# Spectral filtering on sums and differences over frequencies f and f + 64: bfloat16 filter builds and 16-column applications in a two-layer metaformer kernel

## The chip, the cores and the metric

The kernel runs on one core of one Trainium2 chip. The metric is the device time of one execution in microseconds (us), as the median of several runs. The engines are TensorE (PE, with its weight loads shown apart as PEld), VectorE (DVE), ScalarE (ACT), GpSimd (POOL) and SyncE (SP), which here only issues transfers (SPq in the rows).

## The reference, cut to what matters

The network has two layers. Layer 0 is a Mamba block and a mixture of experts; layer 1 is four convolution sweeps and, last, a spectral filter over the 4096 tokens of each of 4 images with 128 channels. Only the last part is touched:

```python
def _stu_conv(phi, u, n):                        # phi (4096, K=16), u (b, 4096, d=128), n = 8192
    sgn = jnp.where(jnp.arange(sl) % 2 == 0, 1.0, -1.0)
    Vf = jnp.fft.rfft(phi, n=n, axis=0)
    Uf_p = jnp.fft.rfft(u, n=n, axis=1)
    Uf_m = jnp.fft.rfft(u * sgn[None, :, None], n=n, axis=1)
    U_plus = jnp.fft.irfft(Vf[None, :, :, None] * Uf_p[:, :, None, :], n=n, axis=1)[:, :sl]
    U_minus = jnp.fft.irfft(Vf[None, :, :, None] * Uf_m[:, :, None, :], n=n, axis=1)[:, :sl]
    return (U_plus, U_minus * sgn[None, :, None, None])
...
s = sigma ** 0.25
out = jnp.einsum('btkd,k,kde->bte', U_plus, s, Mpp)
out = out + jnp.einsum('btkd,k,kde->bte', U_minus, s, Mpm)
```

In the frequency domain the two sums are one matrix product: at each frequency the 128 input channels go through a 128 x 128 complex matrix, which is a weighted sum of 32 matrices (16 filters, plus and minus) with the filters' transforms at that frequency as weights. The minus filters are the plus filters seen from the other half of the spectrum.

## The kernel before, in words

The program is a chain of stages, each closed before the next begins. Four of them matter here.

**filters** (L1402) transforms the filters phi to their values at 32 x 128 frequencies (32 outer, FREQS, and 128 inner) and stores them to DRAM as `phi_hat`, 96 rows to a frequency: 32 weights twice as rounded float32r and once as the rest that rounding left.

**matrices** (L1544) sums the four branches' matrices into `m_stack`, 96 rows of 128 x 128 float32r in SBUF: per tile of 512 columns PE multiplies, ACT copies out of PSUM, DVE subtracts.

**spectral** (L1610) is a loop over the 32 outer frequencies i. Each turn has two halves h of 64 inner frequencies, and each half 16 groups c of 8 output channels. For group c PE makes 8 *builds* (L1789): output channel by output channel it multiplies `m_stack` (96 rows, 128 columns, stationary) by `phi` (96 rows, 128 moving columns: 64 frequencies, real and imaginary). The result lands in `g_bank`, which has two halves; ACT copies even groups to `g` (L1825) and DVE odd ones (L1808). Groups are taken in pairs: after the builds of c and c + 1, PE *applies* (L1753) the matrices that the half before made: for each of 8 frequencies a product with 8 stationary columns (4 images, real and imaginary) and 128 moving float32 columns, in real and imaginary part, four frequencies side by side in four column groups of the array. A float32 matmul shows as two records, so the 16 applications of a pair are x32. Once per half, in the pair of groups 2 and 3, `forward` (L1764, L1765) transforms the next inputs and DVE copies them to `x` (`copy_x`, L1835, L1837). In half 1, in the pairs of groups 4 and 8, `backward` (L1775, L1776) transforms finished outputs back and DVE copies them to `z` (L1844). ACT copies the applied `y_bank` to `y` (L1817, 8 times a turn). SP moves `y` to DRAM (L1684, 16 transfers a turn), loads it again transposed as `y_t` (L1693) for `backward`, and loads the next `phi`, `a`, `fwd` and `inv`. Waits on counting semaphores order all of it; each engine's instructions stand in program order.

**inverse** (L1866) transforms the 32 outer frequencies back.

Of the kernel before, what the change touches and what calls it, by code (L numbers as in the profile page):

```python
# [11 lines left out]
F32 = mybir.dt.float32  # L12
# [1389 lines left out]
def filters_stage(nc, tag, w, phi_dram):  # L1402

    with ExitStack() as ctx:
# [17 lines left out]
        @block.sync  # L1426
        def _(sp):
            sp.dma_start(taps[:], w["phi"]).then_inc(loaded, 16)
            sp.dma_start(table[:], w["forward"].rearrange("f t k n -> t f k n")).then_inc(tables_loaded, 16)
            sp.wait_ge(split, FREQS)  # L1430
            sp.dma_start(phi_dram.rearrange("f q n -> q f n"), out[:].bitcast(F32)).then_inc(stored, 16)
            sp.wait_ge(stored, 16)

        @block.tensor
        def _(pe):
# [5 lines left out]
            pe.wait_ge(spread, 6)  # L1441
            for f in range(FREQS):
                if f >= 4:
                    pe.wait_ge(split, f - 3)
                dst = bank[0:3 * QS, f % 4, 0:256]
                nc.tensor.matmul(dst, inner[:, 2 * f], table[:, f, 1:3], start=True, stop=False)
                nc.tensor.matmul(dst, inner[:, 2 * f + 1], table[:, f, 0:2], start=False, stop=True).then_inc(made, 1)

        @block.scalar
        def _(act):  # L1450
            for f in range(FREQS):
                act.wait_ge(made, f + 1)
                nc.scalar.activation(out[:, f], bank[0:3 * QS, f % 4, 0:256], ACT.Copy).then_inc(rounded, 1)

        @block.vector
        def _(dve):
            dve.wait_ge(transformed, 1)
            by_plane = blocks_bank[:].rearrange("t k p -> t p k")
            for copy in range(3):
                nc.vector.tensor_copy(inner[:, :, QS * copy:QS * copy + FILTERS], by_plane).then_inc(spread, 1)  # L1460
                nc.vector.tensor_scalar(inner[:, :, QS * copy + FILTERS:QS * (copy + 1)], by_plane,
                                        w["alternate"][:, 0:1], None, ALU.mult).then_inc(spread, 1)
            low = slice(2 * QS, 3 * QS)
            for f in range(FREQS):
                dve.wait_ge(rounded, f + 1)
                nc.vector.tensor_tensor(out[low, f], bank[low, f % 4, 0:256], out[low, f].bitcast(F32),
                                        ALU.subtract).then_inc(split, 1)
# [76 lines left out]
def matrices_stage(nc, tag, w, m_stack):  # L1544

    CHUNK = 4 * NT  # L1550
    CHUNKS = C * C // CHUNK
    with ExitStack() as ctx:
        s = Scope(nc, ctx, tag)
        raw = s.sb("raw", [C, 2, CHUNK])
        of_branch = s.sb("of_branch", [C, 4])
        factor = s.sb("factor", [C, 1])
        combine = s.sb("combine", [C, 3 * QS])
        bank = s.ps("bank", [C, 4, NT])
# [4 lines left out]
        split = s.sem("split")  # L1563
        block = ctx.enter_context(nc.Block())
        flat = m_stack[:].rearrange("q e d -> q (e d)")
        TILES = CHUNK // NT

        @block.sync
        def _(sp):
            for c in range(CHUNKS):  # L1570
                if c >= 2:
                    sp.wait_ge(combined, TILES * (c - 1))
# [3 lines left out]
        def _(pe):  # L1576
            pe.wait_ge(step, 4)
            for c in range(CHUNKS):
                pe.wait_ge(loaded[c % 2], 16 * (c // 2 + 1))
                for t in range(TILES):  # L1580
                    if c:
                        pe.wait_ge(split, TILES * (c - 1) + t + 1)
                    nc.tensor.matmul(bank[0:3 * QS, t], combine[:], raw[:, c % 2, NT * t:NT * (t + 1)],
                                     start=True, stop=True).then_inc(combined, 1)

        @block.scalar
        def _(act):
            for n in range(CHUNKS * TILES):
                act.wait_ge(combined, n + 1)
                nc.scalar.activation(flat[:, NT * n:NT * (n + 1)], bank[0:3 * QS, n % TILES],  # L1590
                                     ACT.Copy).then_inc(rounded, 1)

        @block.vector
        def _(dve):

# [7 lines left out]
            for n in range(CHUNKS * TILES):  # L1603
                dve.wait_ge(rounded, n + 1)
                cols = slice(NT * n, NT * (n + 1))
                nc.vector.tensor_tensor(flat[0:QS, cols], bank[0:QS, n % TILES], flat[0:QS, cols].bitcast(F32),
                                        ALU.subtract).then_inc(split, 1)


def spectral_stage(nc, tag, w, m_stack, phi_dram, uhat_dram, y_dram, yhat_dram):  # L1610

# [15 lines left out]
    PARTS = 2 * IMG  # L1627
    with ExitStack() as ctx:
        s = Scope(nc, ctx, tag)
        g = s.sb("g", [C, 2, 2, HALF, C])  # L1630
        phi = s.sb("phi", [3 * QS, 2, 2, HALF], F32R)
        a = s.sb("a", [C, PARTS, C])
# [4 lines left out]
        y_t = s.sb("y_t", [C, PARTS, C])  # L1637
        z = s.sb("z", [C, 2, IMG, C])
        g_bank = s.ps("g_bank", [C, 2, BUILD, 2, HALF])
        y_bank = s.ps("y_bank", [C, 2, 4, C])  # L1640
        x_bank = s.ps("x_bank", [C, IMG, 2, HALF])
# [16 lines left out]
        z_stored = s.sem("z_stored")  # L1658
        zeroed = s.sem("zeroed")
# [4 lines left out]
        def _(sp):  # L1664
            def load_phi(i, n, h, first=False):
# [3 lines left out]
                src = phi_dram[bass.ds(i, 1)].rearrange("o q (r f) -> (o q) r f", r=2)[:, :, HALF * h:HALF * (h + 1)]  # L1669
                sp.dma_start(phi[:, h].bitcast(F32), src).then_inc(phi_loaded[h], 16)  # L1670
# [7 lines left out]
            def move_y(i, n, k, half):  # L1678
# [460 lines left out]
```

## Time and profile before

| | before |
|---|---|
| median of 3 runs | 8792.8 us (8792.09 to 8801.96) |
| profiled execution, its own time | 8794.78 us |
| its span, first to last instruction | 8792.9 us |
| filters (6717.9 to 6764.3 of the span) | 46.4 us |
| matrices (6849.3 to 6884.7) | 35.4 us |
| spectral loop (6908.2 to 8644.0) | 1735.8 us |

The span holds everything between the first and the last instruction; the profiled execution's own time is 1.9 us longer. A "pair" below is one step of the spectral loop: 16 builds and 16 applications; a turn has 16 pairs. In the rows a PE line's second number runs from the first start to the last end of the group, ends included, so neighbouring groups overlap and a step is read from start to start.

### The profile page before, as it was taken

How to read it: one execution, taken by the hardware profiler on the slowest of the kernel's cores; microseconds unless marked ns; L12 is line 12 of the kernel's file. 1: busy time of each engine (PE TensorE's matmuls, PEld its weight loads, DVE VectorE, ACT ScalarE, POOL GpSimd, SP SyncE). 2: the span in 40 equal slices, each digit the busy share in tenths (PEclk: the TensorE clock that was granted, in tenths of full speed). 3: DMA queues.
4: the chain of work that ended last, by engine and by line, in shares of the span. 5: the costliest groups of instructions: out<-in, count | busy, mean ns of one | idle time of the engine just before them, and what ended most of it. 6: DMA issues, size and time to landing. Idle time of an engine off the chain costs nothing. (4 is left out here: it accounts for less than half of the span.)

```text
span 8792.9 us, 158809 instructions
## 1 busy us (share of the span) xinstructions
PE 7002.5 (80%) x54781; PEld 4747.5 (54%) x54798; DVE 5196.1 (59%) x6101; ACT 4582.5 (52%) x7879; POOL 3484.8 (40%) x2280
## 2 busy tenths in 40 slices
PE   5677777666667777677776898999976899999997
PEld 2333333333333333333333445999953688888884
DVE  4777777777777777777776685111143444444443
ACT  4777777776777777777765212333321333333331
POOL 1777777777777777777775000000000000000000
PEclk8989999999999998889988999999998899999998
DMA  1111111111111111111111000000005311111116
GB/s 59 37 40 39 41 39 37 37 37 37 37 37 37 37 36 37 37 40 40 39 40 63 5 0 11 0 0 0 0 4 193 111 47 48 47 47 48 50 47 175
DMA packets 292176, 376.46 MB, mean 43 GB/s; under 512 B 59104, under 2 KB 190944, under 8 KB 287648
## 3 DMA queue, kind: packets, MB, share of 16 engines
q1 hardware_dynamic: 291776, 371.64, 13.6%
q8 instruction: 188, 3.08, 0.1%
q14 instruction: 212, 1.74, 0.1%
HBM read 257.70 MB, written 113.77 MB: 42 GB/s over the span
## 5 line engine op out<-in xcount | busy, mean ns | idle before, releaser
L699 DVE TENSOR_TENSOR_SCAN mamba_h<-mamba_decay,mamba_carry,mamba_inject 128x512 f32<-128x512 f32 x2048 | 2513.0, 1264 | 715.7 <-PE mamba_inject L421 473.6
L802 POOL TENSOR_TENSOR mamba_h<-mamba_h,mamba_c_rep 128x1024 f32<-128x1024 f32 x1024 | 2473.6, 2416 | 80.2
L421 PE MATMUL mamba_inject<-sb_ident,mamba_prod 128*128 128x128 f32 x8200 | 1371.1, 298 | 976.0 <-DVE mamba_h L699 876.1
L421 PEld LDWEIGHTS mamba_inject<-sb_ident,mamba_prod 128*128 128x128 f32 x8200 | 1008.3, 151 | 1979.7 <-DVE mamba_h L699 1381.1
L595 ACT ACTIVATE mamba_decay<-mamba_dt_rep,sb_a_log 128x512 f32<-128x512 f32 x2052 | 1438.5, 713 | 815.8 <-DVE mamba_h L699 813.4
L1808 DVE COPY spectral_g<-spectral_g_bank 128x1024 f32<-128x1024 f32 x512 | 627.2, 1225 | 920.2 <-PE spectral_g_bank L1789 920.2
L1789 PE MATMUL spectral_g_bank<-spectral_phi,m_stack 96*128 96x128 f32 x8192 | 1028.8, 279 | 24.9 <-DMA spectral_phi<-phi_hat 24.9
L1789 PEld LDWEIGHTS spectral_g_bank<-spectral_phi,m_stack 96*128 96x128 f32 x8192 | 956.2, 192 | 137.5 <-issue 137.5
L1164 PE MATMUL sweep_bank<-sweep_run,sb_sweep 128*128 128x128 f32 x9000 | 1008.7, 274 | 16.5 <-DVE sweep_run L1181 16.5
L1164 PEld LDWEIGHTS sweep_bank<-sweep_run,sb_sweep 128*128 128x128 f32 x9000 | 1007.9, 191 | 17.3 <-DVE sweep_run L1181 17.3
L587 ACT ACTIVATE mamba_prod<-mamba_dtu_t,mamba_b_t 128x256 f32<-128x256 f32 x2056 | 966.6, 494 | 0.0
L1825 ACT ACTIVATE spectral_g<-spectral_g_bank 128x1024 f32<-128x1024 f32 x512 | 524.4, 1024 | 728.8 <-PE spectral_g_bank L1789 728.8
L794 POOL TENSOR_TENSOR mamba_carry<-mamba_h,mamba_zero 128x2 f32<-128x2 f32 x1024 | 477.8, 467 | 1043.0 <-DVE mamba_h L699 1038.2
L689 DVE TENSOR_TENSOR mamba_prod<-mamba_dtu_t,mamba_b_t 128x1024 f32<-128x1024 f32 x514 | 823.5, 1602 | 3.7 <-ACT mamba_dtu_t L577 3.7
L1188 DVE TENSOR_TENSOR sweep_run<-sweep_part,wide 128x128 f32<-128x128 f32 x500 | 168.7, 337 | 843.1 <-ACT sweep_part L1200 843.1
L431 PE MATMUL mamba_y_bank<-mamba_h,sb_sum_sel 128*32 128x512 f32 x4104 | 562.6, 621 | 0.0
L1753 PE MATMUL spectral_y_bank<-spectral_g,spectral_x 128*8 128x128 f32 x16640 | 551.4, 273 | 2.2 <-issue 2.1
L368 PE MATMUL mamba_front<-mamba_x_in,sb_conv_w 128*128 128x512 f32 x1056 | 504.8, 601 | 34.5 <-ACT mamba_x_in L520 34.5
L1753 PEld LDWEIGHTS spectral_y_bank<-spectral_g,spectral_x 128*8 128x8 f32 x16640 | 402.4, 89 | 60.0 <-issue 24.4
L1203 ACT ACTIVATE wide<-sweep_run 128x128 f32 x500 | 183.3, 367 | 343.8 <-DVE sweep_run L1188 343.8
L1200 ACT ACTIVATE sweep_part<-sweep_bank,sb_sweep_b 128x128 f32<-128x128 f32 x500 | 183.9, 368 | 319.2 <-PE sweep_bank L1164 319.2
L1817 ACT ACTIVATE spectral_y<-spectral_y_bank 128x512 f32<-128x512 f32 x260 | 155.2, 597 | 360.5 <-PE spectral_y_bank L1753 360.5
(250 smaller groups left out, 7361.0 us busy)
## 6 DMA issues: line engine op xcount, KB each, us to landing
mamba_dt_rep<-dt_kept SPq DMA_DIRECT2D x2080, 64.0 KB, 1.9
dt_kept<-mamba_dt SPq DMA_DIRECT2D x65, 512.0 KB, 2.8
spectral_y_t<-y_within SPq DMA_DIRECT2D x33, 512.0 KB, 3.3
yhat<-spectral_z SPq DMA_DIRECT2D x33, 512.0 KB, 3.9
y_within<-spectral_y SPq DMA_DIRECT2D x520, 32.0 KB
uhat<-forward_out SPq DMA_DIRECT2D x8, 2048.0 KB, 7.6
spectral_a<-uhat SPq DMA_DIRECT2D x32, 512.0 KB, 3.9
inverse_rows<-yhat SPq DMA_DIRECT2D x8, 2048.0 KB, 11.7
```

The costliest lines, as they stand in the source:

```text
L421: mm = nc.tensor.transpose(inject[:, n % 3, C * t:C * (t + 1)], prod[:, j % 2, t, k].rearrange("p n c -> p (n c)"), consts["ident"][:])
L431: mm = nc.tensor.matmul(y_bank[32 * k:32 * (k + 1), half], w["sum_sel"][:], h[:, PARTS * (b % 3) + k], start=(j == 0), stop=(j == QUADS - ...
L587: nc.scalar.activation(prod[:, j % 2, t, :, part], dtu_by_32[:, t], ACT.Identity, scale=b_t[:, q % 2, t, n:n + 1]).then_inc(prod_act, 1)
L595: nc.scalar.activation(decay[:, n % DECAYS], dt_rep[:, k], ACT.Exp, scale=neg_a[:, n:n + 1]).then_inc(decayed, 1)
L689: nc.vector.tensor_tensor(prod[:, j % 2, :, :, part], dtu_by_32, factor, ALU.mult).then_inc(prod_dve, 1)
L699: nc.vector.tensor_tensor_scan(h[:, PARTS * (b % 3) + k], decay[:, n % DECAYS], inject[:, n % 3], carry[:, v, n:n + 1], ALU.mult, ALU.add) ...
L802: nc.gpsimd.tensor_tensor(h[:, at:at + 2], h[:, at:at + 2], c_rep[:, j].unsqueeze(1).to_broadcast([C, 2, NT]), ALU.mult).then_inc(weighed, 1)
L1164: mm = nc.tensor.matmul(bank[:, g, 0:G * SIDE], w["sweep"][:, k, j], run[:, slot, g * G:(g + 1) * G, j:j + SIDE], start=(j == 0), stop=(j ...
L1753: mm = nc.tensor.matmul(y_bank[32 * tile:32 * tile + PARTS, c // 4 % 2, c % 4], x[:, half, f, first:first + PARTS], g[:, half, part, f], s ...
L1789: mm = nc.tensor.matmul(g_bank[:, c % 2, e], m_stack[:, BUILD * c + e], phi[:, h], start=True, stop=True)
L1808: copy(g[:, h, :, :, BUILD * c:BUILD * (c + 1)].rearrange("d r f e -> d (r f) e"), g_bank[:, c % 2].rearrange("d e r f -> d (r f) e")).the ...
L1825: copy_g(act, lambda out, src: nc.scalar.activation(out, src, ACT.Copy), n, h, c, g_act)
```

## The change

Instead of 32 weights (plus and minus) at each of 128 frequencies, the builds take the 16 plus filters at 64 frequencies and two stacks of matrices, sum (half 0) and difference (half 1). The products of a sum and of a difference give the outputs at f and f + 64 after one addition and one subtraction. So in each half the applied input has 16 stationary columns (4 images, real and imaginary, f and f + 64) and the two halves' results are joined: ACT copies one half's result to `y` (`keep_y`), DVE adds the other half's with a sign (`add_y`). The number of builds and of applications stays the same. Precision is kept with six products of bfloat16 parts instead of three of float32r, so the 96 rows of a build are 6 terms of 16 filters in bfloat16. The matrices and the filters are therefore split in three bfloat16 parts each, in longer steps of 2048 columns for the matrices. `x` has one buffer where it had two; `forward` moves in half 0 to the pair of group 10, and `backward` to the pairs of 8 and 12.

```diff
+TERMS = ((0, 0), (0, 1), (1, 0), (1, 1), (0, 2), (2, 0))
...
-            sp.dma_start(phi_dram.rearrange("f q n -> q f n"), out[:].bitcast(F32)).then_inc(stored, 16)
+                for term in range(len(TERMS)):
+                    if TERMS[term][1] == part:
+                        for j in range(4):
+                            for h in range(2):
+                                rows = slice(32 * j + FILTERS * h, 32 * j + FILTERS * (h + 1))
+                                sp.dma_start(by_frequency[j, h, FILTERS * term:FILTERS * (term + 1)],
+                                             parts[rows, part].rearrange("k b (a n) -> k (b a) n", n=128)
+                                             ).then_inc(stored, 16)
...
+                act.wait_ge(combined, n + 1)
+                if n >= 2:
+                    act.wait_ge(lowered, 2 * n - 2)
+                nc.scalar.activation(high[0:ROWS, h], bank[0:ROWS, h], ACT.Copy).then_inc(rounded, 1)
+                act.wait_ge(lowered, 2 * n + 1)
+                nc.scalar.activation(high[0:ROWS, h], rest[0:ROWS, h], ACT.Copy).then_inc(rounded, 1)
...
+                dve.wait_ge(rounded, 2 * n + 1)
+                nc.vector.scalar_tensor_tensor(out=rest[0:ROWS, h], in0=high[0:ROWS, h], scalar=w["less"][0:ROWS, 0:1],
+                                               in1=bank[0:ROWS, h].rearrange("q t n -> q (t n)"), op0=ALU.mult,
+                                               op1=ALU.add).then_inc(lowered, 1)
+                dve.wait_ge(rounded, 2 * n + 2)
+                nc.vector.scalar_tensor_tensor(out=flat[:, h, cols], in0=high[0:ROWS, h],
+                                               scalar=w["less"][0:ROWS, 1:2], in1=rest[0:ROWS, h], op0=ALU.mult,
+                                               op1=ALU.add).then_inc(lowered, 1)
...
-        phi = s.sb("phi", [3 * QS, 2, 2, HALF], F32R)
+        phi = s.sb("phi", [len(TERMS) * FILTERS, 2, 2 * HALF], BF16)
-        x = s.sb("x", [C, 2, HALF, 3 * IMG])
+        x = s.sb("x", [C, HALF, 6 * IMG])
...
-                        mm = nc.tensor.matmul(y_bank[32 * tile:32 * tile + PARTS, c // 4 % 2, c % 4],
-                                              x[:, half, f, first:first + PARTS], g[:, half, part, f],
+                        mm = nc.tensor.matmul(y_bank[32 * tile:32 * tile + ROWS, c // 4 % 2, c % 4],
+                                              x[:, f, first:first + ROWS], g[:, half, part, f],
...
-                                mm = nc.tensor.matmul(g_bank[:, c % 2, e], m_stack[:, BUILD * c + e], phi[:, h],
+                                mm = nc.tensor.matmul(g_bank[:, c % 2, e], m_stack[:, h, BUILD * c + e], phi[:, h],
...
-                        if pair == 2:
-                            forward(i, n, h)
-                        if h == 1 and pair in (4, 8):
-                            backward(i, pair // 8)
+                        if pair == (2 if h else 10):
+                            forward(i, h)
+                        if h == 1 and pair in (8, 12):
+                            backward(i, pair // 12)
...
+                        if h == 1 and c % 4 == 2:
+                            keep_y(i, c // 4)
...
+            def add_y(i, j):
+                dve.wait_ge(applied, 2 * GROUPS * i + (4 * j + 20))
+                dve.wait_ge(y_kept, 4 * i + (j + 1))
+                rows = y[:, j // 2, 4 * (j % 2):4 * (j % 2) + 4]
+                nc.vector.scalar_tensor_tensor(out=rows, in0=y_bank[:, j % 2], scalar=sign[:, 0:1], in1=rows,
+                                               op0=ALU.mult, op1=ALU.add).then_inc(y_added, 1)
...
-            for buffer in (g[:, 1], x[:], y_t[:], y_bank[:]):
+            for buffer in (g[:, 1], x[:], y_t[:], y[:], y_bank[:]):
...
+                        if h == 0 and c % 4 == 3:
+                            add_y(i, c // 4)
+                        if c == (3 if h else 11):
+                            copy_x(i, h)
+                        if h == 1 and c in (9, 13):
+                            copy_z(i, c // 13)
```

Three places show what moves on the engines that wait or are waited for. The first is DVE in half 0 of the spectral loop, at groups 1 to 5 before: a copy of `g`, `copy_x` behind group 3, and the next copies.

```order
L1808 COPY spectral_g<-spectral_g_bank 128x128x8
L1834 REGISTER_ALU
L1835 COPY spectral_x<-spectral_x_bank 128x64x8
L1837 TENSOR_SCALAR spectral_x<-spectral_x_bank 128x64x4
L1807 REGISTER_ALU
```

And DVE in half 0 now, at groups 11 to 15:

```order
L1827 COPY spectral_g<-spectral_g_bank 128x128x8
L1861 REGISTER_ALU
L1862 REGISTER_ALU
L1864 SCALAR_TENSOR_TENSOR spectral_y<-spectral_y_bank,spectral_sign,spectral_y 128x512
L1851 REGISTER_ALU
L1854 COPY spectral_x<-spectral_x_bank 128x32x16
L1856 TENSOR_SCALAR spectral_x<-spectral_x_bank 128x32x8
L1826 REGISTER_ALU
L1827 COPY spectral_g<-spectral_g_bank 128x128x8 x2
```

Between the copy of group 11 and that of group 13 there now stand `add_y` and then `copy_x`; before, `copy_x` stood alone behind group 3.

The second is DVE in the matrices stage, before:

```order
L1598 TENSOR_REDUCE matrices_factor<-matrices_of_branch 128x1
L1600 TENSOR_TENSOR matrices_factor<-matrices_factor,sb_sigma 128x1
L1602 TENSOR_SCALAR matrices_combine<-sb_filter_of,matrices_factor 128x96
L1606 TENSOR_TENSOR m_stack<-matrices_bank,m_stack 32x512 x32
L1552 UNCONDITIONAL_BRANCH
```

and now, where the two last rows stand 16 times in turn:

```order
L1618 TENSOR_REDUCE matrices_factor<-matrices_of_branch 128x1
L1620 TENSOR_TENSOR matrices_factor<-matrices_factor,sb_sigma 128x1
L1622 TENSOR_SCALAR matrices_combine<-sb_filter_of,matrices_factor 128x192
L1627 SCALAR_TENSOR_TENSOR matrices_rest<-matrices_high,sb_less,matrices_bank 96x2048
L1631 SCALAR_TENSOR_TENSOR m_stack<-matrices_high,sb_less,matrices_rest 96x2048
```

The 32 subtractions on 32 rows of 512 became 32 operations on 96 rows of 2048 (ACT's 32 copies of 512 likewise 32 of 2048).

The third is SP in a turn of the spectral loop, from its wait for the moved `y` to the load of the next `a`, before:

```order
L1689 REGISTER_ALU
L1668 ISA
L1670 ISA
L1670 DMA spectral_phi<-phi_hat 96x2x64
L1693 REGISTER_ALU
L1693 DMA spectral_y_t<-y_within 128x1024
L1680 ISA
L1684 ISA
L1684 DMA y_within<-spectral_y 8x8x128
```

and now:

```order
L1704 ISA
L1684 ISA
L1685 ISA
L1685 DMA spectral_phi<-phi_hat 96x128
L1710 DMA spectral_y_t<-y_within 64x2x512
L1710 ISA
L1710 DMA spectral_y_t<-y_within 64x2x512
L1690 REGISTER_ALU
L1691 ISA
L1691 DMA spectral_a<-uhat 128x8x128
```

The load of `y_t` is two transfers instead of one, and the second set of `y` transfers behind it is gone; those of a turn are now 8, of twice the size.

## Rows read from the trace of the kernel before

**Rows 1.** Busy time of each engine in three stretches: filters, matrices, spectral loop.

```profile
6717.90:6764.30 46.40, 30.26 (x128) 22.18 (x128) 13.50 (x32) 12.16 (x32) 0.00 (x0) 0.83 0.23 68
6849.30:6884.70 35.40, 30.19 (x64) 10.42 (x64) 21.70 (x32) 18.98 (x32) 0.00 (x0) 0.95 0.53 198
6908.20:8644.00 1735.80, 1735.39 (x26163) 1556.34 (x26166) 736.90 (x704) 677.22 (x768) 0.00 (x0) 1.00 0.17 48
```

**Rows 2.** Waits in the loop: us in total, times, longest us.

```profile
DVE spectral_g L1808 <- PE spectral_g_bank L1789: 920.2, 512, 6.0
```

**Rows 3.** Timeline of PE, half 1: start us, us, engine, line.

```profile
7536.38 2.00 PE L1789 MATMUL spectral_g_bank<-spectral_phi,m_stack 96*128 96x128 f32 x16
...
7541.14 2.00 PE L1789 MATMUL spectral_g_bank<-spectral_phi,m_stack 96*128 96x128 f32 x16
7542.98 0.65 PE L1775 MATMUL spectral_z_bank<-spectral_inv,spectral_y_t 128*128 128x256 f32 x2
...
7545.84 2.00 PE L1789 MATMUL spectral_g_bank<-spectral_phi,m_stack 96*128 96x128 f32 x16
7547.77 1.06 PE L1753 MATMUL spectral_y_bank<-spectral_g,spectral_x 128*8 128x128 f32 x32
7548.76 2.00 PE L1789 MATMUL spectral_g_bank<-spectral_phi,m_stack 96*128 96x128 f32 x16
```

**Rows 4.** Timeline of DVE in the same stretch.

```profile
7540.25 0.69 DVE L1835 COPY spectral_x<-spectral_x_bank 128x512 f32<-128x512 f32 x1 [0.61 <-PE spectral_x_bank L1765]
7540.86 0.41 DVE L1837 TENSOR_SCALAR spectral_x<-spectral_x_bank 128x256 f32<-128x256 f32 x1
...
7547.88 1.22 DVE L1808 COPY spectral_g<-spectral_g_bank 128x1024 f32<-128x1024 f32 x1 [2.14 <-PE spectral_g_bank L1789]
```

**Rows 5.** Timeline of PE, experts stage: runs of four bfloat16 matmuls.

```profile
5005.72 0.39 PE L937 MATMUL experts_turn_bank<-sb_ident_b,experts_split 128*128 128x128 bf16 x4
...
5016.20 0.40 PE L937 MATMUL experts_turn_bank<-sb_ident_b,experts_split 128*128 128x128 bf16 x4
```

**Rows 6.** Groups of PE and PEld by line: busy us, mean ns of one.

```profile
L937 PE MATMUL experts_turn_bank<-sb_ident_b,experts_split 128*128 128x128 bf16 x124 | 12.3, 222 | 3.0 <-DVE experts_split L1055 2.4
...
L1789 PEld LDWEIGHTS spectral_g_bank<-spectral_phi,m_stack 96*128 96x128 f32 x8192 | 956.2, 192 | 137.5 <-issue 137.5
...
L1753 PEld LDWEIGHTS spectral_y_bank<-spectral_g,spectral_x 128*8 128x8 f32 x16640 | 402.4, 89 | 60.0 <-issue 24.4
```

**Rows 7.** Groups of ACT and DVE by line, whole span.

```profile
L1590 ACT ACTIVATE m_stack<-matrices_bank 96x512 fp32r<-96x512 f32 x32 | 19.0, 593 | 31.0 <-PE matrices_bank L1583 31.0
L1825 ACT ACTIVATE spectral_g<-spectral_g_bank 128x1024 f32<-128x1024 f32 x512 | 524.4, 1024 | 728.8 <-PE spectral_g_bank L1789 728.8
...
L1339 DVE SCALAR_TENSOR_TENSOR x_sb<-ar_bank,sb_segment,x_sb 128x512 f32 x32 | 24.0, 751 | 62.0 <-PE ar_bank L1326 62.0
...
L675 DVE SCALAR_TENSOR_TENSOR mamba_dt<-mamba_dtu,mamba_front 128x1024 f32<-128x1024 f32 x65 | 78.5, 1208 | 64.1 <-ACT mamba_dtu L561 64.1
...
L1305 DVE SCALAR_TENSOR_TENSOR sb_m_u<-sb_m_u_all,sb_weight,sb_m_u 128x384 f32<-128x384 f32 x3 | 1.9, 619 | 0.1
```

**Rows 8.** SP's timeline in half 1, and a load's median us to landing.

```profile
7534.35 1.66 SPq L1684 DMA_DIRECT2D y_within<-spectral_y  x4
7537.97 0.62 SPq L1670 DMA_DIRECT2D spectral_phi<-phi_hat  x1
7538.77 0.46 SPq L1693 DMA_DIRECT2D spectral_y_t<-y_within  x1
...
spectral_y_t<-y_within SPq DMA_DIRECT2D x33, 512.0 KB, 3.3
```

**Rows 9.** Timeline of SP at the end of filters and start of forward.

```profile
6749.06 0.36 SPq L1431 DMA_DIRECT2D phi_hat<-filters_out  x1
6764.26 0.81 SPq L1493 DMA_DIRECT2D forward_rows<-turned  x2
```

More of the change, by code:

```diff
@@ L1440, in _ @@
             pe.wait_ge(tables_loaded, 16)
[L1441 to L1447, printed above, removed]
+            pe.wait_ge(spread, 2)
+            for b in range(2):
+                for f in range(FREQS // 2 * b, FREQS // 2 * (b + 1)):
+                    j, a = f % 4, f // 4 % 4
+                    dst = bank[32 * j:32 * (j + 1), b, 128 * a:128 * (a + 1)]
+                    nc.tensor.matmul(dst, inner[:, 2 * f], table[:, f, 1:3, 0:64], start=True, stop=False,
+                                     skip_group_check=True)
+                    mm = nc.tensor.matmul(dst, inner[:, 2 * f + 1], table[:, f, 0:2, 0:64], start=False, stop=True,
+                                          skip_group_check=True)
+                mm.then_inc(made, 1)
         @block.scalar
         def _(act):
-            for f in range(FREQS):
-                act.wait_ge(made, f + 1)
-                nc.scalar.activation(out[:, f], bank[0:3 * QS, f % 4, 0:256], ACT.Copy).then_inc(rounded, 1)
+            for b in range(2):
+                act.wait_ge(made, b + 1)
+                nc.scalar.activation(parts[:, 0, b], bank[:, b], ACT.Copy).then_inc(rounded, 1)
+            for b in range(2):
+                act.wait_ge(split, b + 1)
+                nc.scalar.activation(parts[:, 1, b], rest[:, b], ACT.Copy).then_inc(rounded, 1)
         @block.vector
@@ L1458, in _ @@
             by_plane = blocks_bank[:].rearrange("t k p -> t p k")
[L1459 to L1467, printed above, removed]
+            for h in range(2):
+                nc.vector.tensor_scalar(inner[:, :, FILTERS * h:FILTERS * (h + 1)], by_plane,
+                                        w["alternate"][:, h:h + 1], None, ALU.mult).then_inc(spread, 1)
+            for b in range(2):
+                dve.wait_ge(rounded, b + 1)
+                nc.vector.tensor_tensor(rest[:, b], bank[:, b], parts[:, 0, b], ALU.subtract).then_inc(split, 1)
+            for b in range(2):
+                dve.wait_ge(rounded, b + 3)
+                nc.vector.tensor_tensor(parts[:, 2, b], rest[:, b], parts[:, 1, b], ALU.subtract).then_inc(split, 1)
 def forward_stage(nc, tag, w, turned_dram, uhat_dram):
@@ L1579, in _ @@
                 pe.wait_ge(loaded[c % 2], 16 * (c // 2 + 1))
-                for t in range(TILES):
+                for h in range(2):
                     if c:
-                        pe.wait_ge(split, TILES * (c - 1) + t + 1)
-                    nc.tensor.matmul(bank[0:3 * QS, t], combine[:], raw[:, c % 2, NT * t:NT * (t + 1)],
-                                     start=True, stop=True).then_inc(combined, 1)
+                        pe.wait_ge(lowered, 4 * c + 2 * h - 3)
+                    for t in range(TILES):
+                        mm = nc.tensor.matmul(bank[0:ROWS, h, t], combine[:, h], raw[:, c % 2, NT * t:NT * (t + 1)],
+                                              start=True, stop=True)
+                    mm.then_inc(combined, 1)
         @block.scalar
         def _(act):
-            for n in range(CHUNKS * TILES):
+            for n in range(2 * CHUNKS):
+                c, h = n // 2, n % 2
                 act.wait_ge(combined, n + 1)
-                nc.scalar.activation(flat[:, NT * n:NT * (n + 1)], bank[0:3 * QS, n % TILES],
-                                     ACT.Copy).then_inc(rounded, 1)
+                if n >= 2:
[3 more added lines that the diff above has]
+                nc.scalar.activation(high[0:ROWS, h], rest[0:ROWS, h], ACT.Copy).then_inc(rounded, 1)
         @block.vector
@@ L1626, in spectral_stage @@
     BUILDS = C // BUILD
-    PARTS = 2 * IMG
+    ROWS = 4 * IMG
     with ExitStack() as ctx:
@@ L1857, in _ @@
                         copy_g(dve, nc.vector.tensor_copy, n, h, c, g_dve)
-                        if c == 3:
-                            copy_x(n, h)
-                        if h == 1 and c in (5, 9):
-                            copy_z(i, c // 9)
+                        if h == 0 and c % 4 == 3:
[4 more added lines that the diff above has]
+                            copy_z(i, c // 13)
+            for j in range(4):
+                add_y(FREQS, j)
             for pair in range(2):
```

180 lines of the change are left out of this document (100 added, 80 removed).

## The prediction, made before the changed kernel was run

> **What bounds the kernel now.** I read the stretches first [rows 1]: the spectral loop is 1735.8 us of 8792.9, PE is busy for all of it (1735.39), its clock is granted at 1.00 (2.4 GHz), and DVE and ACT work for 736.9 and 677.2 us only. The waits agree: DVE's copies of `g` waited 920 us for PE's builds [rows 2]. So here PE sets the time, and what counts is how PE's turn is made up. Its timeline gives that from start to start [rows 3]: builds at 7545.84, applications at 7547.77, next builds at 7548.76. A plain pair is 1.93 us of builds and 0.99 of applications, 2.92 together. The pair with `forward` runs from 7536.38 to 7541.14, 4.76, so `forward` costs 1.84; that with `backward` from 7541.14 to 7545.84, 4.70, so `backward` costs 1.78. A turn of 16 pairs, two of each extra, is 16 x 2.92 + 2 x 1.84 + 2 x 1.78 = 54.0 us, and 32 turns 1727 of the 1735.8.
>
> **The builds.** Their number stays, their type changes. A float32r build takes 956.2 / 8192 = 0.117 us of weight loading [rows 6], and 16 of them with 0.06 to spare make the 1.93. A bfloat16 build with its own 128-column load is not in the loop's trace, but four of just this form stand in a row in the experts stage: 0.39 and 0.40 us from first start to last end [rows 5], of which one takes 0.222 [rows 6], so (0.39 - 0.222) / 3 = 0.056 to (0.40 - 0.222) / 3 = 0.059 apiece. Bounds for a long run: 0.056, the shortest seen, and 0.117, no faster than now. I take 0.060, near the row of the same form. The block becomes 16 x 0.060 plus 0.06 to 0.15 of change-over, say 1.07 us.
>
> The trace shows no run of 16 such pairs of load and matmul. The Trainium skill speaks against my value: its page "TensorE: Matmul & The Clock Gate", section "Back-to-back issue gap", gives about 81 ns a matmul for a sustained stream of loads and matmuls of 128 columns, against 56 ns isolated. By the row a turn is 41.2 us (below); by the page it would be some 5.4 us more, an estimate.
>
> **The applications.** Same count, 16 stationary columns instead of 8. A load of 8 columns takes 89 ns, one of 128 takes 192 [rows 6], so 8 more columns cost about 7 ns. If all 32 loads of a pair stood on the path, that is 0.22 us; if hidden, nothing. The 32 passes start in 0.99 us, 31 ns apart, while a load is 89 ns long: loads already run under other column groups' streams. I take 0.02. Lower bound 0, upper 0.22, which is 113 us in 512 pairs.
>
> So a plain pair comes to 1.07 + 1.01 = 2.08 us, and the loop to about 2.08 x 16 + 2 x 1.84 + 2 x 1.78 = 40.5 us a turn, if nobody else is late.
>
> **Who is late next.** DVE's copy of the odd group takes 1.22 and starts 2.04 after the pair's builds, as they end (7547.88 - 7545.84) [rows 3, 4]; now about 1.2 after. It ends at 2.4; PE wants that half of `g_bank` again at 2.08 + 0.5 = 2.6. Slack 0.2, so plain pairs stay PE's; below a pair of about 2.0 DVE's copy would set the pace, which is the floor of the gain. ACT's 1.02 for the even group has more room, and with 4 `keep_y` of 0.6 it has fewer extras than its 8 copies before.
>
> `add_y` is a DVE operation of the form of L1339, 0.75 us [rows 7]. Behind groups 3, 7 and 15 it runs from 2.4 to 3.15, and DVE's next copy is due at 2.08 + 1.2 = 3.3: free. Were a pair 2.0, it would cost nothing or 0.05. Behind group 11 it is not free: this pair holds `forward`, its applications end at 3.92 after the pair's start, and only then can `add_y` run (to 4.7), with `copy_x` (0.69 + 0.41 [rows 4]) queued behind it, to 5.85. The copy of group 13 was due at 3.92 + 1.2 = 5.1; it ends at 7.1, and PE wanted the bank at 6.5. PE waits 0.6 to 0.8; I take 0.7 a turn. `copy_x` in half 1 has no `add_y` ahead and runs under the applications. Turn: 41.2 us.
>
> Loop: (54.0 - 41.2) x 32 = **-410 us**. Bounds from pairs of 1.98 and 2.30 (0.060 builds and all loads on the path): -460 and -305.
>
> **y's way round.** `backward` needs `y` out, back and transposed. Now: half 1 starts about 7533.46 (one 2.92 before the `forward` pair's 7536.38), the last `y` issue ends at 7536.01, the wait for landing ends about 1.9 later, `phi` and `y_t` are issued at 7537.97 and 7538.77, and 3.3 after that `y_t` is there, at 7542.1 [rows 8]: 8.6 us after the half's start, with 0.9 to spare before `backward` at 7542.98 [rows 3]. After: DVE's `add_y` behind group 15 ends about 1.1 us into half 1, four issues at 0.42 take 1.7, landing 1.9 to 2.3 (double the size), the `phi` issue and two for `y_t` 1.2, landing 3.3 to 3.9: 9.2 to 10.2 us. PE reaches `backward` after four pairs, one with `forward`: 4 x 2.08 + 1.84, and 1.07 of builds, 11.2. Slack 1 to 2 us, so it costs nothing. Without that cover each us late costs 32 us.
>
> **Matrices.** The stage was 35.4 us with PE busy for 30.2 [rows 1]. Now ACT and DVE alternate on tiles of 96 x 2048, 16 times: ACT rounds, DVE subtracts, ACT rounds, DVE subtracts, and only the next tile's first rounding lies under the last subtraction. ACT's copies cost 593 ns at 512 columns and 1024 at 1024, so 1.88 us at 2048; DVE's operation with scalar and tensor 751 at 512 and 1208 at 1024, 2.3 at 2048 [rows 7], and with both sources in SBUF 619 at 384, on the same line. Per tile 2.3 + 1.88 + 2.3 + 0.15 of hand-overs = 6.6, 16 times 106, and 8 to 10 for the first products and the first rounding: 115 us, **+80 us**. PE's products (double, some 60 us) lie under it. Bounds: +60 if the second subtraction, which reads one bfloat16 source, went twice as fast; +100 if each hand-over cost 0.5 us.
>
> **Filters and the rest.** PE's 30.3 us [rows 1] shrink to 8 to 15 (half the columns, four column groups). The one store, issued at 6749.06, held the stage until 6764.26 [rows 9]; in its place 48 small ones are issued from about 6730, at 0.36 to 0.62 each (the two issues in [rows 8, 9]): 17 to 30 us, and 2 to land. End 6749 to 6762 instead of 6764: -15 to -2, I take **-9**. One more memset and a later first load of `phi`: **+3**, 0 to 5. The tail after the loop is alike.
>
> **Sum.** -410 + 80 - 9 + 3 = -336. The span 8792.9 becomes 8457, the execution 8459 with its 1.9; the profiled one stood 2.0 above the median, so I name 8458 us.
>
> **Rivals.** (A) *Long bfloat16 runs are slower than four in a row*, between 0.060 and 0.117, say 0.085: a pair is 2.08 + 16 x 0.025 = 2.48, DVE's lateness of 0.7 goes, a turn is 46.9, the loop gives 227, total 8640. For it: no long run in the trace. Against: the four runs show both load and matmul keeping 0.056 to 0.059. The skill's 81 ns, from the page above, would do much the same: an estimate of 8630 (32 x 5.4 more than the forecast).
>
> (B) *y comes late to `backward`*: two halves of `y_t` or longer `y` transfers use up the slack of 1 to 2 us. At 2 us beyond it, 64 us: 8522. The rows have 0.9 us of slack now, so small slips matter.
>
> (C) *The builds gain nothing* (0.117 stays): the loop stays, the stages around it add 80 - 9 + 3: 8867, slower. It decides at 0.117 - 74 / 8192 us = 0.108 apiece: above that the change loses. This is also the case in which the change doesn't do what it says. Against it: rows 5, whose four matmuls would then take 0.57 us.
>
> **How the numbers follow.** Forecast 0.77, own range 8410 to 8515 (loop at pairs of 2.0 to 2.15, matrices and filters by their bounds); A 0.08, B 0.12, C 0.03. The range 8395 to 8580 holds the forecast's range and B and leaves A, C and the far ends out. Faster by over 0.2% (what a measurement can tell here): forecast, A and B, 0.96; C slower 0.03; within 0.2% 0.01.
>
> **What would show it.** Right: builds at about 0.06 apiece; PE's next start after 2.0 to 2.15 in plain pairs, PE over 95% busy at a clock of 1.00; the copy of group 13 late by 0.7; matrices 105 to 125 us with DVE nearly always busy; the loop near 1320 us. Wrong: builds over 0.075, PE waiting for `y_t` at L1794, DVE's copies back to back with PE waiting in every pair, or matrices over 140.

## The result and the profile after

| | before | after |
|---|---|---|
| median, measured side by side | 8794.2 us (8792.1 to 8802.0, 4 runs) | 8411.4 us (8406.2 to 8416.7, 4 runs) |
| profiled execution, its span | 8794.78, 8792.9 us | 8409.0, 8407.2 us |

The ratio is 0.9565, 95% interval 0.9553 to 0.9577: 383 us faster. The forecast was 8458, 47 us too slow; the result lies inside its own range, but only 1 us from the fast end of 8410. The first view is the busy time of each engine in four stretches of the kernel after: filters, matrices, the gap to the loop, the loop (columns: stretch, length, then PE, PEld, DVE, ACT, POOL with their instructions, granted clock, share of DMA, GB/s).

```profile
6716.30:6748.00 31.70, 6.15 (x128) 5.70 (x128) 2.67 (x4) 2.34 (x4) 0.00 (x0) 0.55 0.26 50
6832.40:6945.90 113.50, 68.54 (x128) 22.74 (x128) 73.78 (x32) 58.85 (x32) 0.00 (x0) 0.86 0.17 62
6945.90:6971.00 25.10, 0.00 (x0) 0.00 (x0) 18.64 (x5) 0.00 (x0) 0.00 (x0) 0.50 0.01 2
6971.00:8258.00 1287.00, 1266.39 (x26160) 1071.18 (x26163) 817.89 (x832) 590.45 (x640) 0.00 (x0) 1.00 0.23 63
```

Against [rows 1] the loop went from 1735.8 to 1287.0 us, matrices from 35.4 to 113.5, filters from 46.4 to 31.7. PE is still busy for 98% of the loop (1266.39 of 1287) at a granted clock of 1.00: the loop is shorter because PE's own work is shorter. Its timeline in half 1 shows which work (start us, us, engine, line, operation and count):

```profile
7602.47 1.07 PE L1808 MATMUL spectral_g_bank<-spectral_phi,m_stack 96*128 96x128 bf16 x16
7603.47 1.07 PE L1771 MATMUL spectral_y_bank<-spectral_g,spectral_x 128*16 128x128 f32 x32
7604.47 1.07 PE L1808 MATMUL spectral_g_bank<-spectral_phi,m_stack 96*128 96x128 bf16 x16
7605.37 0.65 PE L1794 MATMUL spectral_z_bank<-spectral_inv,spectral_y_t 128*128 128x256 f32 x2
```

From start to start a block of builds is 1.00 us (1.93 before, [rows 3]), one of applications 1.00 (0.99), a pair 2.00 (2.92). The groups of the loop give the kinds (busy us, mean ns of one | idle before them, and what ended it):

```profile
L1808 PE MATMUL spectral_g_bank<-spectral_phi,m_stack 96*128 96x128 bf16 x8192 | 553.7, 220 | 54.0 <-DMA spectral_phi<-phi_hat 38.9 <-DVE spectral_g L1827 15.1
...
L1808 PEld LDWEIGHTS spectral_g_bank<-spectral_phi,m_stack 96*128 96x128 bf16 x8192 | 460.4, 98 | 168.6 <-issue 141.2 <-DVE spectral_g L1827 20.6 <-ACT spectral_g L1844 6.8
L1771 PEld LDWEIGHTS spectral_y_bank<-spectral_g,spectral_x 128*16 128x16 f32 x16435 | 404.1, 96 | 70.0 <-issue 22.2
```

A build costs 460.4 / 8192 = 0.056 us by its loads, and (1.07 - 0.22) / 15 = 0.057 by the timeline. Of PE's waits inside the loop two kinds remain: 15.1 us on DVE's copies, and a few ahead of `backward` (us in total, times, longest):

```profile
PE spectral_g_bank L1808 <- DVE spectral_g L1827: 15.1, 32, 0.5
PE spectral_z_bank L1794 <- issue: 4.8, 9, 1.2
```

DVE's wait for builds fell from 920 us [rows 2] to 337.

### The profile page after: what moved, and what is told of

Same layout as the page of the kernel before. It is cut to its first block and busy times, and to the rows that moved or that the text cites. A ratio compares the mean times of both kernels' runs of the same rounds, so it can differ in the third digit from the quotient of the medians.

```text
span 8407.2 us, 158285 instructions
## 1 busy us (share of the span) xinstructions
PE 6528.0 (78%) x54845; PEld 4246.6 (51%) x54862; DVE 5304.5 (63%) x6202; ACT 4520.1 (54%) x7719; POOL 3484.2 (41%) x2280
## 3 DMA queue, kind: packets, MB, share of 16 engines
q14 instruction: 212, 1.74, 0.1%
## 5 line engine op out<-in xcount | busy, mean ns | idle before, releaser
L1844 ACT ACTIVATE spectral_g<-spectral_g_bank 128x1024 f32<-128x1024 f32 x512 | 524.3, 1024 | 604.2 <-PE spectral_g_bank L1808 604.2
L1808 PE MATMUL spectral_g_bank<-spectral_phi,m_stack 96*128 96x128 bf16 x8192 | 553.7, 220 | 54.0 <-DMA spectral_phi<-phi_hat 38.9
L1771 PE MATMUL spectral_y_bank<-spectral_g,spectral_x 128*16 128x128 f32 x16640 | 555.2, 274 | 0.8 <-issue 0.7
L1808 PEld LDWEIGHTS spectral_g_bank<-spectral_phi,m_stack 96*128 96x128 bf16 x8192 | 460.4, 98 | 168.6 <-issue 141.2
L1771 PEld LDWEIGHTS spectral_y_bank<-spectral_g,spectral_x 128*16 128x16 f32 x16640 | 409.7, 96 | 70.9 <-issue 23.1
L403 PE MATMUL mamba_misc<-mamba_x_dbl,sb_spread_c 128*128 128x512 f32 x518 | 282.2, 627 | 8.0 <-ACT mamba_c_rep L570 7.3
```

Source lines behind the costliest of these rows:

```text
L1771: mm = nc.tensor.matmul(y_bank[32 * tile:32 * tile + ROWS, c // 4 % 2, c % 4], x[:, f, first:first + ROWS], g[:, half, part, f], start=(pa ...
L1808: mm = nc.tensor.matmul(g_bank[:, c % 2, e], m_stack[:, h, BUILD * c + e], phi[:, h], start=True, stop=True)
L1844: copy_g(act, lambda out, src: nc.scalar.activation(out, src, ACT.Copy), n, h, c, g_act)
```

## The experiments

The theory going in: the type of the builds pays for nearly everything; PE's own work sets the length of a turn; two small losses remain, the wait behind group 11 in the loop and the alternation of ACT and DVE in matrices. The rivals: the gain came from the new order or the y transfers; loads of applications lie on the path; copies already set the pace. All edits are to the kernel after, and all times are set against its 8411.4 us.

### The builds in float32r

```diff
-  mm = nc.tensor.matmul(g_bank[:, c % 2, e], m_stack[:, h, BUILD * c + e], phi[:, h],
+  mm = nc.tensor.matmul(g_bank[:, c % 2, e], m_r[:], phi_r[:],
```

`m_r` and `phi_r` are fixed float32r operands of 96 x 128 each.

> The builds of the changed kernel, with the same 256 a turn, the same banks, copies, applications and order, run on float32r operands of the same shape (96 rows, 128 stationary and 128 moving columns) in place of bfloat16; the operands are fixed, so the filters that come out are not the reference's. Theory 1 (the type of the builds pays for the loop): a build costs about 0.117 us as in the kernel before, a block of 16 builds 1.9 us, a pair of groups 2.9 us, and the loop is back near 1735 us: total 8840 to 8880 us. Theory 2 (the gain came with the new order, the wider applications or the y transfers): the loop stays near 1287 us and the total within 30 us of 8411.

Measured: 8875.2 us (8873.9 to 8876.1), +464, 0.9% slower than before the change (ratio 1.009, 1.0075 to 1.0106). PE's timeline and the group of builds:

```profile
7605.07 2.00 PE L1810 MATMUL spectral_g_bank<-spectral_phi_r,spectral_m_r 96*128 96x128 f32 x16
7607.01 1.07 PE L1773 MATMUL spectral_y_bank<-spectral_g,spectral_x 128*16 128x128 f32 x32
7608.00 2.00 PE L1810 MATMUL spectral_g_bank<-spectral_phi_r,spectral_m_r 96*128 96x128 f32 x16
```

```profile
L1810 PEld LDWEIGHTS spectral_g_bank<-spectral_phi_r,spectral_m_r x8192: 186/192/338, 6975.1 to 8720.6; 96*128 96x128 f32 x200
```

The block of builds is 1.94 us again and the pair 2.93, a load 192 ns (minimum, median and maximum in the row). Theory 1 holds: the whole gain of the loop is the type of the builds. A turn, read from start to start in the trace, is 54.11 us here and was 54.00 before the change. Without the type the change loses 80 us, as rival C had it (8867). Both operands of a build changed type together, so the runs do not separate what the load gives from what the product gives.

The Trainium skill's page "TensorE: Matmul & The Clock Gate", section "Weight-path perf modes — Fast Weight Load (FWL) and DoubleRow", says that loads of 128 weights in a type other than FP32 go by a path of about twice the speed. The trace fits it, 98 ns in bfloat16 and 192 in float32r with the same 96 x 128 operand; the page does not name float32r, and no run here shows which path a load took.

### Half the stationary columns in the applications

```diff
-  mm = nc.tensor.matmul(y_bank[32 * tile:32 * tile + ROWS, c // 4 % 2, c % 4],
-                        x[:, f, first:first + ROWS], g[:, half, part, f],
+  mm = nc.tensor.matmul(y_bank[32 * tile:32 * tile + ROWS // 2, c // 4 % 2, c % 4],
+                        x[:, f, first:first + ROWS // 2], g[:, half, part, f],
```

> The applications load 8 stationary columns in place of 16 (the other half of the applied rows is left out, so that the output is not the reference's); their number, order and moving data stay. Theory 1 (the loads lie beside the product before them, an application costs what its 128 moving float32 columns cost): a block of 32 applications stays at 0.99 to 1.01 us, total 8400 to 8412 us. Theory 2 (a part of the load is on the path, as the upper bound of the prediction has it, 0.22 us a pair of groups): 113 us less, near 8300 us.

Measured: 8411.9 us (8403.3 to 8416.5): no difference. The load of an application takes 90 ns in the median, and a block of applications still starts 0.99 us ahead of what follows:

```profile
7602.49 1.06 PE L1771 MATMUL spectral_y_bank<-spectral_g,spectral_x 128*8 128x128 f32 x32
7603.48 1.07 PE L1808 MATMUL spectral_g_bank<-spectral_phi,m_stack 96*128 96x128 bf16 x16
```

A turn without a wait ahead of `backward` takes 39.74 us against 39.84, which is 0.006 us a pair. So the 8 further columns cost next to nothing, and the 0.02 us a pair of the prediction was ample.

### Half of the builds

```diff
-  for e in range(BUILD):
+  for e in range(0, BUILD, 2):
```

> Every second build is left out (the banks hold zeros there, so the filters are not the reference's); all copies, applications and waits stay. Theory 1 (TensorE sets the turn, VectorE is the next with 33.5 us busy of a turn of 39.8): TensorE has 128 x 0.056 = 7.2 us less in a turn, the turn falls to VectorE's floor of 33.5 to 35.5 us, and the total to 8410 - 32 x (4.3 to 6.3) = 8208 to 8273 us. Theory 2 (the turn of copy and build, not TensorE's work, already sets the pair of 2.00 us): under 60 us less.

Measured: 8318.1 us (8315.0 to 8319.0), -93: between the two theories. PE was the bound, but only a little above the next one, and that is not DVE's sum of work. PE and DVE in plain pairs:

```profile
7611.54 1.07 PE L1771 MATMUL spectral_y_bank<-spectral_g,spectral_x 128*16 128x128 f32 x32
7612.54 0.79 PE L1808 MATMUL spectral_g_bank<-spectral_phi,m_stack 96*128 96x128 bf16 x8
7613.26 1.07 PE L1771 MATMUL spectral_y_bank<-spectral_g,spectral_x 128*16 128x128 f32 x32
```

```profile
7611.65 1.22 DVE L1827 COPY spectral_g<-spectral_g_bank 128x1024 f32<-128x1024 f32 x1 [0.49 <-PE spectral_g_bank L1808]
```

A pair is 1.72 us: DVE copies for 1.22, and waits 0.49 while PE fills the half of `g_bank` that the copy has freed. Copy and build share one half of the bank and follow one another in a ring: the copy needs the builds' result, and the next builds need the half that the copy has freed. With all 8 builds the wait is about 4 x 0.056 longer, 0.71, and this ring 1.93 us, an estimate from these rows: the pair of 2.00 lies only 0.07 above it. So of the expected 7.2 us a turn the pairs give 16 x 0.28 = 4.5, and in the turn read longer waits take back 1.7: for group 13 1.14 us instead of 0.47, for `y_t` 1.0. That leaves 2.8 x 32 = 90 of the 93, an estimate too. In four of the turns such a wait for `y_t`, of 1.4 to 1.8 us, was followed by a granted clock of 0.50, and these turns took 38.8 to 39.1 us where the others behind the first took 36.5 to 37.4. One of them, behind a wait of 1.54 us that ended at 7118.59 (length, PE busy, granted clock, share of DMA, GB/s):

```profile
7119.60:7121.00 1.40, 1.40 (x5) 0.50 0.00 1
```

The ring also limits what the kernel with 8 columns could have gained in all to about 0.07 us a pair, 36 us; that reading rests on its block of 0.99 and its turn, not on the total.

### `forward` two groups later in half 0

```diff
-  if pair == (2 if h else 10):
+  if pair == (2 if h else 12):
       forward(i, h)
...
-  if c == (3 if h else 11):
+  if c == (3 if h else 13):
       copy_x(i, h)
```

> In the first half of a turn the forward transform stands at pair 12 in place of 10, and VectorE's copy of its result behind group 13 in place of 11, so that no addition to y stands directly ahead of that copy. Theory 1 (the addition and the copy behind group 11 delay the copy of group 13, for which TensorE waits 0.47 to 0.64 us each turn): the wait goes, 0.5 to 0.7 us a turn, 15 to 22 us in all: 8389 to 8396 us. Theory 2 (the wait only moves to group 15 and the start of the next half, since VectorE has the same work in all): within 5 us of 8411.

Measured: 8389.0 us (8387.2 to 8391.4), -22.4. First DVE, then PE, of the kernel after, at groups 11 to 13:

```profile
7630.06 0.75 DVE L1864 SCALAR_TENSOR_TENSOR spectral_y<-spectral_y_bank,spectral_sign,spectral_y 128x512 f32<-128x512 f32 x1 [1.73 <-PE spectral_y_bank L1771]
7630.73 0.68 DVE L1854 COPY spectral_x<-spectral_x_bank 128x512 f32<-128x512 f32 x1
7631.33 0.41 DVE L1856 TENSOR_SCALAR spectral_x<-spectral_x_bank 128x256 f32<-128x256 f32 x1
7631.66 1.21 DVE L1827 COPY spectral_g<-spectral_g_bank 128x1024 f32<-128x1024 f32 x1
```

```profile
7631.84 0.62 PE L1808 MATMUL spectral_g_bank<-spectral_phi,m_stack 96*128 96x128 bf16 x8
7632.93 0.62 PE L1808 MATMUL spectral_g_bank<-spectral_phi,m_stack 96*128 96x128 bf16 x8 [0.47 <-DVE spectral_g L1827]
```

Without the wait the eight odd builds would start 0.45 behind the even ones; they start 1.09 behind, 0.64 late. With `forward` at pair 12 DVE is back at its rhythm, with idle time ahead of the copy behind `copy_x`:

```profile
7623.78 0.69 DVE L1854 COPY spectral_x<-spectral_x_bank 128x512 f32<-128x512 f32 x1 [0.61 <-PE spectral_x_bank L1784]
7624.39 0.42 DVE L1856 TENSOR_SCALAR spectral_x<-spectral_x_bank 128x256 f32<-128x256 f32 x1
7625.78 1.22 DVE L1827 COPY spectral_g<-spectral_g_bank 128x1024 f32<-128x1024 f32 x1 [0.97 <-PE spectral_g_bank L1808]
```

The wait is gone from the list of waits, and those ahead of `backward` in the loop grew only from 4.8 to 6.2 us in all: theory 1. 32 x 0.64 is 20.5 of the 22.4.

### `backward` where it was

```diff
-  if h == 1 and pair in (8, 12):
-      backward(i, pair // 12)
+  if h == 1 and pair in (4, 8):
+      backward(i, pair // 8)
```

(and `copy_z` behind groups 5 and 9.)

> The backward transforms stand at pairs 4 and 8 of the second half, as in the kernel before the change, in place of 8 and 12, and the copies of z with them. Theory 1 (y comes back transposed only about 10 us into the second half, its landing is a fixed delay): TensorE waits about 4 us at the first backward of every turn, and the second has no wait: 32 x 3.3 to 4.1, 105 to 130 us, total 8515 to 8540 us. Theory 2 (the transfers are early enough anyway): within 10 us of 8411.

Measured: 8597.8 us (8596.5 to 8599.9), +186, well above both. The wait is what theory 1 said, and it is not all:

```profile
PE spectral_z_bank L1794 <- issue: 121.0, 32, 5.0
```

These are 32 waits of 2.3 to 5.0 us, 3.8 on average, and 116 us more in all than in the kernel after. The rest is seen in one turn, PE's timeline and then stretches of it (length, PE busy, granted clock, share of DMA, GB/s):

```profile
7557.40 0.67 PE L1794 MATMUL spectral_z_bank<-spectral_inv,spectral_y_t 128*128 128x256 f32 x2 [3.39 <-issue]
...
7560.38 1.60 PE L1771 MATMUL spectral_y_bank<-spectral_g,spectral_x 128*16 128x128 f32 x32
7561.91 1.07 PE L1808 MATMUL spectral_g_bank<-spectral_phi,m_stack 96*128 96x128 bf16 x16
...
7564.81 0.65 PE L1794 MATMUL spectral_z_bank<-spectral_inv,spectral_y_t 128*128 128x256 f32 x2
...
7566.69 1.07 PE L1771 MATMUL spectral_y_bank<-spectral_g,spectral_x 128*16 128x128 f32 x32
```

```profile
7557.40:7559.39 1.99, 1.99 (x7) 0.68 0.60 197
7559.39:7560.38 0.99, 0.99 (x4) 0.50 0.00 0
7560.38:7561.91 1.53, 1.53 (x33) 0.62 0.00 0
7561.91:7563.90 1.99, 1.99 (x52) 1.00 0.00 0
```

Behind the wait of 3.39 us the granted clock falls to 0.50, which is 1.2 of 2.4 GHz, and is back at 1.00 by 7561.91. It falls to 0.50 behind each of the 32 waits. The first `backward` takes 2.98 us (7557.40 to 7560.38), the second, at full clock, 1.88; the applications behind it 1.53 instead of 1.00. That is 1.6 us in this turn. Over the loop PE is busy for 1331.2 us in place of 1266.4 with the same work: 65 us, and with the 116 of waiting 181 of the 186. An idle microsecond of PE costs more than itself here: 186 us for 116 of waiting.

### Matrices with three buffers

```diff
-  high = s.sb("high", [C, 2, CHUNK], BF16)
-  rest = s.sb("rest", [C, 2, CHUNK])
+  high = s.sb("high", [C, 3, CHUNK], BF16)
+  rest = s.sb("rest", [C, 3, CHUNK])
...
+  first(0)
   for n in range(2 * CHUNKS):
+      if n + 1 < 2 * CHUNKS:
+          first(n + 1)
       ... second step on tile n
```

(on ACT and on DVE alike, each kind of step with its own semaphore.)

> Only the stage that makes the matrices is changed: three buffers for high and rest in place of two, and VectorE's first and ScalarE's first step on tile n+1 are issued ahead of the second steps on tile n, with a semaphore for each kind of step. Theory 1 (the 113.5 us of this stage are a chain of VectorE 2.35, ScalarE 1.9, VectorE 2.35 us in which each waits for the other): VectorE runs on without waiting, 4.7 us a tile in place of 6.6, and the stage takes 80 to 90 us: total 23 to 33 us below the changed kernel, 8378 to 8388 us. Theory 2 (the two engines hold each other up when they work at once, so that the steps grow longer, or TensorE is the bound with its 68 us busy): less than 10 us gained.

Measured: 8382.0 us (8379.7 to 8384.0), -29.4. In the kernel after the change, one tile followed another at 6.58 us (second subtractions at 6936.96 and 6943.54), each engine waiting for the other:

```profile
6936.96 2.35 DVE L1631 SCALAR_TENSOR_TENSOR m_stack<-matrices_high,sb_less,matrices_rest 96x2048 bf16<-96x2048 bf16 x1 [1.98 <-ACT matrices_high L1612]
6939.23 2.34 DVE L1627 SCALAR_TENSOR_TENSOR matrices_rest<-matrices_high,sb_less,matrices_bank 96x2048 f32<-96x2048 bf16 x1
6941.60 1.91 ACT L1612 ACTIVATE matrices_high<-matrices_rest 96x2048 bf16<-96x2048 f32 x1 [2.91 <-DVE matrices_rest L1627]
6943.54 2.35 DVE L1631 SCALAR_TENSOR_TENSOR m_stack<-matrices_high,sb_less,matrices_rest 96x2048 bf16<-96x2048 bf16 x1 [1.98 <-ACT matrices_high L1612]
```

With three buffers and the new order DVE's rows stand back to back, a tile every 4.52 us, and no operation grew longer:

```profile
6903.02 2.34 DVE L1631 SCALAR_TENSOR_TENSOR matrices_rest<-matrices_high,sb_less,matrices_bank 96x2048 f32<-96x2048 bf16 x1
...
6905.28 2.34 DVE L1643 SCALAR_TENSOR_TENSOR m_stack<-matrices_high,sb_less,matrices_rest 96x2048 bf16<-96x2048 bf16 x1
...
6907.55 2.34 DVE L1631 SCALAR_TENSOR_TENSOR matrices_rest<-matrices_high,sb_less,matrices_bank 96x2048 f32<-96x2048 bf16 x1
```

### Both gains together, and then `backward` later

The first kernel has the two edits above; the second also has this (and `copy_z` behind groups 11 and 15):

```diff
-  if h == 1 and pair in (8, 12):
-      backward(i, pair // 12)
+  if h == 1 and pair in (10, 14):
+      backward(i, pair // 14)
```

> The two edits that are expected to gain, the matrices stage with three buffers and the forward transform at pair 12, in one kernel. If both theories hold the gains add, since they lie in different stages: 23 to 33 us and 15 to 22 us, total 8356 to 8373 us. If the wait of the loop only moves: 8378 to 8388 us.

> The version with both gains, and in it the backward transforms at pairs 10 and 14 of the second half in place of 8 and 12, each copy of z with them. The turns of the changed kernel are not all alike: 39.83 us where y has landed in time, 40.1 to 41.1 in some 15 of 32, with a wait ahead of the first backward product. Theory 1 (in those turns y_t lands up to a microsecond behind the first backward transform, and such a wait also lowers TensorE's clock for the products behind it): every turn comes to 39.2 us, 6 to 10 us in all: 8352 to 8356 us. Theory 2 (the long turns come from something else, such as the transfers of phi or a): 8360 to 8364 us.

Measured: 8361.8 us (8358.9 to 8364.4), -49.6 of 51.8 if the two gains added in full, and with `backward` later 8351.4 (8345.5 to 8352.4), 10 us less again. That is the fastest version: ratio to before 0.9491 (0.9478 to 0.9504). Its loop ran 1257 us with PE busy for 1256.05:

```profile
6939.00:8196.00 1257.00, 1256.05 (x26124) 1068.81 (x26128) 820.94 (x832) 590.07 (x640) 0.00 (x0) 1.00 0.23 64
```

From start to start 30 of its turns take 39.19 us alike; with both gains alone the turns behind the first took 39.19 to 40.49. The long turns were thus the late `y_t`. One of them in the kernel after shows how it comes, on PE and then by the issues on SP:

```profile
7363.40 1.07 PE L1808 MATMUL spectral_g_bank<-spectral_phi,m_stack 96*128 96x128 bf16 x16
7365.58 0.67 PE L1794 MATMUL spectral_z_bank<-spectral_inv,spectral_y_t 128*128 128x256 f32 x2 [1.11 <-issue]
```

```profile
7359.10 1.32 SPq L1710 DMA_DIRECT2D spectral_y_t<-y_within  x2
7360.69 0.43 SPq L1691 DMA_DIRECT2D spectral_a<-uhat  x1
```

`backward` waits for both loads of `y_t`. Here the first landed 3.5 us after its issue and the second 5.6 us after its own (issues, KB, us to landing):

```profile
spectral_y_t<-y_within SPq DMA_DIRECT2D x1, 256.0 KB, 3.5
spectral_y_t<-y_within SPq DMA_DIRECT2D x1, 256.0 KB, 5.6
```

PE started `backward` 0.09 us after the second had landed, and so it does in every late turn. The load of `a`, 512 KB, is issued 0.8 us behind the second load. That it is what makes `y_t` late was not tried. It follows alike in 31 turns, prompt and late, so it does not by itself tell them apart; in the last turn, which has no load of `a`, the second load took 3.85 us here and up to 4.02 in the other versions with bfloat16 builds, as in a prompt turn. The landings also alternate from turn to turn, 4.0 and 4.7 us in the median, and why stays open. My expectation said that such a wait also lowers the clock. It doesn't here: behind the 1.11 us the granted clock stayed at 1.00, and so it did behind the longest such wait of this loop, 1.22 us.

## Why the prediction was right, point by point

| term | predicted | measured |
|---|---|---|
| loop | -410 | -448.8 (1735.8 - 1287.0) |
| matrices | +80 | +78.1 (113.5 - 35.4) |
| filters | -9 | -14.7 (31.7 - 46.4) |
| memset and first load | +3 | +1.6 (25.1, before 23.5) |
| sum of the four | -336 | -383.8 (the span fell by 385.7) |

The sum came out 47 us too slow and **the builds** were the mis-sized term. 0.060 us was taken and 0.056 to 0.057 measured, the lower bound of the four-matmul rows [rows 5, 6]; and the change-over between the kinds, 0.06 to 0.15 on top, came to about 0.1. The pair is 2.00, not 2.08; 0.08 x 512 = 41 us is more than the loop's whole miss of 39, since the late `y_t` (below) gave some 8 back. Rival A fell: long runs of 16 keep the spacing of runs of four. The Trainium skill's 81 ns a matmul for sustained loads and matmuls of 128 columns (page "TensorE: Matmul & The Clock Gate", section "Back-to-back issue gap") does not hold in these runs, and the measurement decides.

**The applications**: right, as the kernel with 8 columns shows. **Who is late next**: the delay behind group 11 was predicted at 0.7 a turn; it is 0.64, and its removal gave 22.4 us. The statement that copies have 0.2 us of slack in plain pairs was too generous: by the ring estimate 0.07. The floor of 2.0 for the pair, which the prediction drew there, was too high by the same token; the ring is 1.93. PE stayed the bound, so no time hung on it.

**y's way round** was the weakest step: "Slack 1 to 2 us, so it costs nothing". PE reaches `backward` 4 x 2.00 + 1.84 + 0.90 = 10.7 us into half 1, not 11.2, since pairs are shorter than I took them; in the turn of the timeline above the half so began at 7594.63. SP issued the second load of `y_t` at about 7600.9, 6.3 us into the half, about as predicted. The landing was mis-sized: 3.3 to 3.9 us was taken. In the 31 turns with a load of `a` behind it the second load took 3.8 to 5.6 us, 4.3 in the median, and was there 10.1 to 12.0 us into the half, 10.6 in the median, against the 9.2 to 10.2 predicted. (The 3.8 that the profile gives for `y_t` is the median of both loads; the first alone has 3.6.) That leaves 0.1 us in the median turn and none in a late one. From issue to issue of `phi`'s load in half 1, 18 of 30 turns take 39.8 to 40.0 us and 12 take 40.1 to 41.1; the mean of 40.07 is 0.24 above the undisturbed 39.83, some 8 us in 32 turns. Rival B was real, then, at an eighth of the price given, and PE waiting for `y_t` at L1794, which the prediction had named as a sign of being wrong, was there with 4.8 us in all. The price of 32 us per us late fits these short waits; it was too low for the longer ones with the clock down behind them, where the kernel with `backward` early paid 186 for 116 of waiting.

**Matrices**: 6.58 us a tile against 6.6, both operations of DVE 2.34 to 2.35; a bfloat16 source brought no speed. In part this was luck: the straight line through the two rows that the prediction names (751 ns at 512 columns, 1208 at 1024) gives 2.12 us at 2048, not the 2.3 that it took, and with 2.12 the tile would have been 6.3 us and the term about +74. The expected pattern, DVE nearly always busy, was wrong: 73.8 of 113.5 us, since each tile leaves it idle for 1.98 while ACT rounds, and this is what three buffers and the new order took back. **Filters**: 48 issues, 0.437 us long in the median and 22.87 from the first start to the last end, and the next stage's load 1.74 behind them:

```profile
6723.14 22.87 SPq L1440 DMA_DIRECT2D phi_hat<-filters_parts  x48
6747.75 0.83 SPq L1510 DMA_DIRECT2D forward_rows<-turned  x2
```

The price of an issue was right; they began at 6723, not at about 6730, and PE was busy for 6.15 us, less than the 8 to 15 taken. **Rival C** is shown by its own kernel: with float32r builds 8875 us, predicted 8867.

## What to carry to other kernels

Where one engine is busy for all of a loop, take its turn apart from start to start and price each piece by the nearest row of the same form: four matmuls in another stage gave 0.056 to 0.059 us for the 8192 here, which took 0.056 to 0.057. When the bound gets faster, look for what now stands in a row behind it: a transfer that lands late (10 us here), an extra operation ahead of a copy (22), two engines that alternate on one tile (29). The first two were had by moving a few lines, the third by one more buffer and a new order. Price a transfer's slack load by load and by its spread: here the median of both loads, 3.8 us, hides that the second, for which PE waits, takes 4.3.

## What the runs showed of the hardware beyond that

Behind each of 32 waits of PE of 2.3 to 5.0 us within a busy loop the granted clock fell to 0.50, with 1.6 us of slower work in the turn shown. With half the builds it fell behind 4 of the 9 waits of 1.42 to 1.83 us and behind none of the shorter ones; in the kernel after the change, where the longest such wait in the loop was 1.22 us, it stayed at 1.00. The floating-point kind of a load shows in its row, 98 ns in bfloat16 against 192 in float32r for one shape, while loads of 8 and of 16 float32 columns take 90 and 96 ns and differ by 0.1 us in a turn of 256 applications. A load of 256 KB issued 0.8 us behind another took 3.8 to 5.6 us to land where the first took 3.5 to 3.8.
